# A modulated linear layer and a GRU over 256 steps: steps written out, one fp32 bulk product a step, gate biases as operands

## The chip, the cores and the metric

The kernel runs on one core of one Trainium2 chip. The metric is device time in microseconds of one execution, the median of several. The core's engines are TensorE (PE; its weight loads are shown as PEld), VectorE (DVE), ScalarE (ACT), GpSimd (POOL) and SyncE (SP, which only issues DMAs here).

## The reference

```python
# x: (8, 256, 256) = batch, step, channel; cond: (8, 256); all fp32
ys = cond / sqrt(256)
d = rsqrt(einsum('bi,io->bo', ys * ys, w_mod * w_mod) + 1e-8)
x1 = x + einsum('bsi,io->bso', x * ys[:, None, :], w_mod) * d[:, None, :]
Xz, Xr, Xh = x1 @ Wxz.T + bxz, x1 @ Wxr.T + bxr, x1 @ Wxh.T + bxh
H = cond
for t in range(256):
    Z = sigmoid(Xz[t] + H @ Whz.T + bhz)
    R = sigmoid(Xr[t] + H @ Whr.T + bhr)
    H_tilda = tanh(Xh[t] + (R * H) @ Whh.T + bhh)
    H = Z * H + (1 - Z) * H_tilda
    Y[t] = H @ Whq.T + bhq
return x1 + Y
```

The bias and recurrent weights are scaled up (Whr by 50, bxr and bhr by 64), so the recurrence is sensitive to rounding and the kernel keeps fp32 accuracy by splitting operands.

## The kernel before

Channels lie on the 128 partitions, in KC = 2 chunks; the free dimension is step times batch (B = 8). The gates are R, Z, G (G is the tanh). A recurrent product is made of bf16 parts: the fp32 recurrent weights are split once into three bf16 parts (`w_part`), and h and r*h are split each step into three parts by VectorE (`split_h`, L318 to L328, and L420 to L430: own word, then rest, then rest of the rest, each a subtraction that waits for the one before). A gate of a step is 24 products of 128x128 by 8 columns (`gate_products`, L571: six weight and operand parts, for two chunks in and two out); gate Z is 12 products by 24 columns.

One step t, in the order of each engine's queue:
- TensorE (L605 to L626): gate R's 24 products as parts of h come; gate Z's 12; one bulk product; gate G's 24 products as parts of r*h come; five more bulk products.
- ScalarE (L296 to L306): two sigmoids of R, one for each chunk (L298, PSUM to PSUM, into `r_bank` and `z_bank`); Z's sigmoid, as 1 - Z (L301); two tanh (L304); a copy that seeds the next step's Z sum (L286).
- VectorE (L419 to L451): r*h for both chunks (L421), its splits (L425, L429), the sum of Z's parts (L433), in some steps the output (`finish`, L405, steps 4 and 5 of a block) or `take_z` (L357, steps 10 and 11); two scans that make the new h (L448); its splits.

Bulk work is what does not hang on h of the same step: 16 steps are a block, and during a block TensorE makes the output projection of the block before (`out`, 24 products of 128 columns, in steps 0 to 3) and the input projections of the next block (`in`, 72 products for Z, R and G). Each is six bf16 products (`PRODUCTS`, L480) of weight parts by operand parts; 96 for 16 steps, six a step. The parts of x1, w_in and w_out are made by GpSimd (L244 to L270): it splits the weights between its sums of x1, and x1 in 16 pieces (L264 to L270). The biases of R and G enter as matrix products as well: `bias_rows` in bf16 parts against `ones`, one more product in each of steps 8 to 15 (`in_bias`, L485; `BIAS_AT`, L505). VectorE makes the parts of `bias_rows` before the recurrence (L380 to L387). The first block's input projections are fp32 products straight from x1 and w_in (`in_tile`, L466), as is the last output projection (`out_tile`, L473); the program traces an fp32 product as two records.

The steps stand in a hardware loop on each engine: four bodies of 64 steps (`Fori(0, ITERS)`, L227, L292, L413, L597), with semaphore values that come from registers.

Before the recurrence: x, the weights and cond are loaded; VectorE scales x (L342), TensorE makes the linear layer in four groups (L462), VectorE multiplies by d (L352, `modulate`), GpSimd adds x (L252).

## Time and profile before

| | us |
|---|---|
| median of 3 runs | 712.47 (712.17 to 713.28) |
| span of the profiled execution | 711.9 |
| TensorE busy | 672.9 (95%) |
| VectorE busy | 471.0 (66%) |
| ScalarE busy | 215.8 (30%) |
| GpSimd busy | 43.8 (6%) |

```profile
PE   5878999999969999999997999999996999999998
DVE  4887666666746667676664766667664676767665
ACT  2012333332322333333332333333332333333332
POOL 3784000000000000000000000000000000000000
L535 PE MATMUL chunk_bank<-hidden,w_part 128*128 128x8 bf16 x6144 | 210.9, 173 | 13.6 <-issue 10.7
L518 PE MATMUL y_bank<-hidden,w_out 128*128 128x128 bf16 x192 | 67.3, 352 | 0.0
```

The first four lines are the page's second part: the span in 40 slices, the busy share of each engine in tenths. The last two are groups of instructions: line, engine, operation, output and inputs, shapes, count, then busy time, mean ns of one, and idle time before them with what ended it. Matmuls overlap, so their durations add up to more than their time; times between starts say more. TensorE is busy nearly everywhere, with a dip at three places (slices 12, 22 and 31) and in the first 60 us.

### The profile page before, as it was taken

Reading aid. Unit: us, or ns where it says so; the run is one execution under the profiler, and the core shown is the slowest. Engines: PE = TensorE matmul, PEld = TensorE weight load, DVE = VectorE, ACT = ScalarE, POOL = GpSimd, SP = SyncE. Lnnn points to the kernel's source line nnn. Section 1 sums busy time; section 2 is a strip of 40 time slices with the busy share of each in tenths; the row PEclk is TensorE's granted clock in tenths of the full one; section 3 lists DMA queues with packets and bytes.
Section 4 is the critical chain, followed back from the end, with each engine's and each line's share of the span. In section 5 each row is a group of like instructions: output and inputs, shape, how many; then the busy total and the mean of one; then the engine's idle time right before and its main releaser. Section 6 shows DMA issues by size and latency. Waiting matters only on the chain.

```text
span 711.9 us, 40676 instructions
## 1 busy us (share of the span) xinstructions
PE 672.9 (95%) x17100; PEld 619.7 (87%) x17100; DVE 471.0 (66%) x3690; ACT 215.8 (30%) x1543; POOL 43.8 (6%) x53
## 2 busy tenths in 40 slices
PE   5878999999969999999997999999996999999998
PEld 3467999999969999999986999999995999999997
DVE  4887666666746667676664766667664676767665
ACT  2012333332322333333332333333332333333332
POOL 3784000000000000000000000000000000000000
PEclk9955555555555555555555555555555555555555
DMA  7000000000000000000000000000000000000000
GB/s 247 1 2 11 4 11 5 11 5 4 12 7 11 4 4 12 3 12 4 11 6 5 12 3 12 4 11 5 8 8 6 12 4 11 5 4 12 3 11 11
DMA packets 7034, 9.45 MB, mean 13 GB/s; under 512 B 848, under 2 KB 5200, under 8 KB 6832
## 3 DMA queue, kind: packets, MB, share of 16 engines
q1 hardware_dynamic: 6288, 6.17, 2.6%
q8 instruction: 142, 2.33, 1.3%
q14 instruction: 60, 0.49, 0.2%
q10 hardware_dynamic: 544, 0.46, 0.2%
HBM read 4.40 MB, written 2.23 MB: 9 GB/s over the span
## 4 chain that ended last, share of the span: by engine, by line
PE 90%; DVE 5%; issue 3%; DMA 1%; ACT 1%; DVEq 0%; SPq 0%; ACTq 0%
PE chunk_bank L535 45%; PE z_rec_bank L535 15%; PE chunk_bank L526 12%; PE y_bank L518 9%; PE z_bank L526 6%; DMA x<-x_cm 1%; PE chunk_bank L487 1%; DVE xs L342 1%; DVE hidden L448 1%; PE chunk_bank L462 1%; DVE r_hidden L425 1%; DVE lin L352 0%; PE r_bank L462 0%; DVE bias_rows L383 0%; DVE hidden L322 0%
## 5 line engine op out<-in xcount | busy, mean ns | idle before, releaser
L535 PEld LDWEIGHTS chunk_bank<-hidden,w_part 128*128 128x128 bf16 x6144 | 194.7, 104 | 45.2 <-issue 11.5
L535 PE MATMUL chunk_bank<-hidden,w_part 128*128 128x8 bf16 x6144 | 210.9, 173 | 13.6 <-issue 10.7
L535 PE MATMUL chunk_bank<-r_hidden,w_part 128*128 128x8 bf16 x6144 | 208.7, 169 | 3.4 <-DVE r_hidden L429 2.9
L535 PEld LDWEIGHTS chunk_bank<-r_hidden,w_part 128*128 128x128 bf16 x6144 | 199.8, 106 | 4.3 <-DVE r_hidden L429 3.2
L535 PE MATMUL z_rec_bank<-hidden,w_part 128*128 128x24 bf16 x3072 | 148.9, 201 | 7.1 <-issue 7.1
L448 DVE TENSOR_TENSOR_SCAN hidden<-scan_mul,hidden 128x24 f32<-128x24 f32 x512 | 84.1, 205 | 90.2 <-ACT hidden L304 87.8
L535 PEld LDWEIGHTS z_rec_bank<-hidden,w_part 128*128 128x128 bf16 x3072 | 123.9, 112 | 7.4 <-issue 7.4
L421 DVE TENSOR_TENSOR r_hidden<-r_bank,hidden 128x8 f32<-128x8 f32 x256 | 42.6, 166 | 129.7 <-ACT r_bank L298 129.7
L301 ACT ACTIVATE scan_mul<-z_pre 128x16 f32<-128x16 f32 x256 | 57.3, 224 | 209.1 <-DVE z_pre L433 209.1
L298 ACT ACTIVATE r_bank<-chunk_bank 128x8 f32<-128x8 f32 x256 | 41.5, 162 | 244.3 <-PE chunk_bank L535 244.3
L304 ACT ACTIVATE hidden<-chunk_bank 128x8 f32<-128x8 f32 x512 | 74.2, 183 | 0.6 <-PE chunk_bank L535 0.6
L429 DVE TENSOR_TENSOR r_hidden<-r_hidden 128x8 f32<-128x8 f32 x512 | 73.9, 173 | 0.0
L425 DVE TENSOR_TENSOR r_hidden<-r_hidden 128x8 f32<-128x8 f32 x512 | 73.1, 171 | 0.0
L322 DVE TENSOR_TENSOR hidden<-hidden 128x8 f32<-128x8 f32 x514 | 73.0, 174 | 0.0
L326 DVE TENSOR_TENSOR hidden<-hidden 128x8 f32<-128x8 f32 x514 | 73.0, 174 | 0.0
L526 PE MATMUL chunk_bank<-x_rest,w_in 128*128 x256 | 67.7, 306 | 0.0
L518 PE MATMUL y_bank<-hidden,w_out 128*128 128x128 bf16 x192 | 67.3, 352 | 0.0
L433 DVE TENSOR_REDUCE z_pre<-z_rec_bank 128x16 f32<-128x64 f32 x256 | 55.5, 217 | 6.6 <-PE z_rec_bank L535 6.6
L518 PE MATMUL y_bank<-hidden,w_out_rest 128*128 128x128 bf16 x192 | 55.3, 349 | 0.0
L526 PE MATMUL chunk_bank<-x,w_in_rest 128*128 x256 | 50.6, 286 | 0.0
L286 ACT ACTIVATE z_rec_bank<-z_in 128x16 f32<-128x16 f32 x256 | 47.4, 185 | 0.0
L328 DVE COPY hidden<-hidden 128x16 f32<-128x16 f32 x257 | 45.1, 175 | 0.0
(74 smaller groups left out, 622.8 us busy)
## 6 DMA issues: line engine op xcount, KB each, us to landing
out_cm<-result SPq DMA_DIRECT2D x17, 128.0 KB, 2.2
x<-x_cm SPq DMA_DIRECT2D x4, 512.0 KB, 9.5
w_rec<-w_rec_cm SPq DMA_DIRECT2D x1, 768.0 KB, 8.4
w_in<-w_in_cm SPq DMA_DIRECT2D x1, 768.0 KB, 10.1
w_mod<-w_mod_cm ACTq DMA_DIRECT2D x1, 256.0 KB, 3.0
w_out<-w_out_cm SPq DMA_DIRECT2D x1, 256.0 KB, 9.2
bias_rows<-gate_bias ACTq DMA_DIRECT2D x1, 192.0 KB, 3.1
cond<-cond_cm SPq DMA_DIRECT2D x1, 8.0 KB, 2.5
```

What stands on the lines that cost most here:

```text
L286: nc.scalar.activation(z_rec_bank[:, 0:KC * Z_GROUPS * B].rearrange("p (m g b) -> p m g b", m=KC, g=Z_GROUPS)[:, :, PARTS, :], z_in[:, par ...
L301: nc.scalar.activation(scan_mul[:, :, 2::3], z_pre[:, :, :], ACT.Sigmoid, scale=-1.0)
L304: nc.scalar.activation(hidden[:, k, (s - 1) % SLOTS, 3:3 + PART:3], pre(p, G, k, j, j + 1), ACT.Tanh).then_inc(g_ready[k], 1)
L322: nc.vector.tensor_tensor(h_word(k, slot, 1), h_word(k, slot), h_parts(k, slot, 0, 1), ALU.subtract).then_inc(h_rest[k], 1)
L326: nc.vector.tensor_tensor(h_word(k, slot, 2), h_word(k, slot, 1), h_parts(k, slot, 1, 2), ALU.subtract).then_inc(h_rest2[k], 1)
L425: nc.vector.tensor_tensor(r_hidden[:, k, 1, :], r_hidden[:, k, 0, :], rh_parts(k, 0, 1), ALU.subtract).then_inc(rh_rest[k], 1)
L429: nc.vector.tensor_tensor(r_hidden[:, k, 2, :], r_hidden[:, k, 1, :], rh_parts(k, 1, 2), ALU.subtract).then_inc(rh_rest2[k], 1)
L433: nc.vector.tensor_reduce(z_pre[:, :, :], z_rec_bank[:, 0:KC * Z_GROUPS * B].rearrange("p (m g b) -> p m b g", m=KC, g=Z_GROUPS), axis=myb ...
L448: nc.vector.tensor_tensor_scan(hidden[:, k, s % SLOTS, 0:PART], scan_mul[:, k, :], hidden[:, k, before, 2:2 + PART], 0.0, ALU.mult, ALU.ad ...
L518: mm = nc.tensor.matmul(y_bank[:, m * BC:(m + 1) * BC], W_OUT[wp][:, k, cols], h_parts(k, slice((1 - p) * BLOCK, (2 - p) * BLOCK), part, p ...
L526: mm = nc.tensor.matmul(pre(1 - p, gate, m, 0, BLOCK), W_IN[wp][:, gate, k, cols], X1[part][:, k, bass.ds((n + 2) * BC, BC)], start=first ...
L535: return nc.tensor.matmul(cols, w_part[wp][:, gate, k, m * P:(m + 1) * P], moving, start=first, stop=True, skip_group_check=True)
```

## The change

- The loops are gone: all 256 steps are written out on every engine, with constant semaphore values.
- The input and output projections in the recurrence are fp32 products, one tile a step behind gate G (`bulk(n, j)`): steps 0 to 3 of a block the output projection, 4 to 7 Z's, 8 to 11 R's, 12 to 15 G's input projection. The first block makes no outputs and the last no inputs.
- No part of x1, w_in, w_out or the bias rows is made any more; GpSimd only makes d and sums x1. The zero-filled margins of x1 go, and the memsets for them.
- The biases of R and G are summed once by four fp32 products of the bias rows (two partitions) with `ones`, ahead of the linear layer on TensorE, copied to SBUF (`gate_bias_cm`) and given to the sigmoid and tanh as their bias operand, one value a partition.
- `take_z` moves from steps 10 and 11 to steps 8 and 9. There are 16 stores in place of 17.

```diff
-        w_in, w_in_rest, w_in_rest2 = (sb(name, [P, 3, KC, C]) for name in ("w_in", "w_in_rest", "w_in_rest2"))
-        w_out, w_out_rest, w_out_rest2 = (sb(name, [P, KC, C]) for name in ("w_out", "w_out_rest", "w_out_rest2"))
+        w_in = sb("w_in", [P, 3, KC, C])
+        w_out = sb("w_out", [P, KC, C])
         w_rec = sb("w_rec", [P, 3, KC, C])
         w_rec_rest = sb("w_rec_rest", [P, 3, KC, C])
...
+        bias_rows = sb("bias_rows", [2, 2, C])
+        ones = sb("ones", [2, 1])
+        gate_bias_cm = sb("gate_bias_cm", [P, 2, KC])
         z_bx_bh = sb("z_bx_bh", [P, 2, KC])
         bias_z = sb("bias_z", [P, KC])
         z_in = sb("z_in", [P, 2, KC, BLOCK, B])
...
-                if i == 0:
-                    pool.wait_ge(ld_wout, 16)
-                    split_weight(w_out, w_out_rest, w_out_rest2, 1)
-                if i == 2:
-                    pool.wait_ge(ld_win, 16)
-                    split_weight(w_in, w_in_rest, w_in_rest2, 2)
-            pool.wait_ge(x1_ready, 1 + GROUPS)
-            with pool.Fori(0, NB) as n:
-                cols = bass.ds((n + 2) * BC, BC)
-                nc.gpsimd.tensor_tensor(x1_rest[:, :, cols], x1[:, :, cols], high(x1[:, :, :])[:, :, cols],
-                                        ALU.subtract).then_inc(x1_own, 1)
-                pool.wait_ge(x1_own, n + 1)
-                nc.gpsimd.tensor_tensor(x1_rest2[:, :, cols], x1_rest[:, :, cols], high(x1_rest[:, :, :])[:, :, cols],
-                                        ALU.subtract).then_inc(x1_parts, 1)
...
+            act.dma_start(bias_rows[:, :, :], gate_bias[0:2, :, :]).then_inc(ld_bias, 16)
             act.dma_start(z_bx_bh[:, :, :], z_bias).then_inc(ld_zbias, 16)
...
-            with act.Fori(0, ITERS) as it:
-                for s in range(BODY):
-                    t = it * BODY + s
-                    p, j = s // BLOCK % 2, s % BLOCK
-                    for k in range(KC):
-                        act.wait_ge(pre_r[k], t + 1)
-                        nc.scalar.activation(r_gate[k], pre(p, R, k, j, j + 1),
-                                             ACT.Sigmoid).then_inc(r_ready[k], 1)
-                    act.wait_ge(pre_z, t + 1)
-                    nc.scalar.activation(scan_mul[:, :, 2::3], z_pre[:, :, :], ACT.Sigmoid, scale=-1.0)
-                    for k in range(KC):
-                        act.wait_ge(pre_g[k], t + 1)
-                        nc.scalar.activation(hidden[:, k, (s - 1) % SLOTS, 3:3 + PART:3], pre(p, G, k, j, j + 1),
-                                             ACT.Tanh).then_inc(g_ready[k], 1)
-                    seed_z((s + 1) // BLOCK % 2, (s + 1) % BLOCK)
+            act.wait_ge(bias_ready, 2)
+
+            for t in range(T):
+                p, j = t // BLOCK % 2, t % BLOCK
+                for k in range(KC):
+                    act.wait_ge(pre_r[k], t + 1)
+                    nc.scalar.activation(r_gate[k], pre(p, R, k, j, j + 1), ACT.Sigmoid,
+                                         bias=gate_bias_cm[:, 0, k:k + 1]).then_inc(r_ready[k], 1)
+                act.wait_ge(pre_z, t + 1)
+                nc.scalar.activation(scan_mul[:, :, 2::3], z_pre[:, :, :], ACT.Sigmoid, scale=-1.0)
+                for k in range(KC):
+                    act.wait_ge(pre_g[k], t + 1)
+                    nc.scalar.activation(hidden[:, k, (t - 1) % SLOTS, 3:3 + PART:3], pre(p, G, k, j, j + 1), ACT.Tanh,
+                                         bias=gate_bias_cm[:, 1, k:k + 1]).then_inc(g_ready[k], 1)
...
-            nc.vector.memset(ones[:, :], 1.0)
+            nc.vector.memset(ones[:, :], 1.0).then_inc(bias_ready, 1)
...
-            dve.wait_ge(ld_bias, 16)
-            for group in (64, 32):
-                rows = bias_rows[group:group + 32, :, :]
-                own(nc.vector.tensor_tensor(rows, rows, high(rows), ALU.subtract))
             modulate(1)
             scale_x(3)
-            rows = bias_rows[64:96, :, :]
-            nc.vector.tensor_tensor(rows, rows, high(rows), ALU.subtract).then_inc(bias_ready, 1)
+            dve.wait_ge(bias_summed, 1)
+            nc.vector.tensor_copy(gate_bias_cm[:, :, :], z_rec_bank[:, KC * B:KC * B + 2 * KC]
+                                  .rearrange("p (g k) -> p g k", g=2)).then_inc(bias_ready, 1)
...
-            PRODUCTS = ((0, 0), (1, 0), (2, 0), (0, 1), (1, 1), (0, 2))
-            W_IN = [high(w[:, :, :, :]) for w in (w_in, w_in_rest, w_in_rest2)]
-            X1 = [high(x[:, :, :]) for x in (x1, x1_rest, x1_rest2)]
-            W_OUT = [high(w[:, :, :]) for w in (w_out, w_out_rest, w_out_rest2)]
-
-            def in_bias(parity, gate, m, steps):
-
-                return nc.tensor.matmul(pre(parity, gate, m, steps.start, steps.stop),
-                                        high(bias_rows[:, :, :])[:, gate // 2, m * P:(m + 1) * P],
-                                        ones[:, 0:(steps.stop - steps.start) * B], start=False, stop=True,
-                                        skip_group_check=True)
...
-            BIAS_AT = dict(zip(range(BLOCK - 8, BLOCK), [(gate, m, half) for m in range(KC) for gate in (R, G)
-                                                         for half in HALVES]))
-
-            def bulk(at, n, p):
-
-                what, gate, m, k, i = BULK[at]
-                wp, part = PRODUCTS[i]
-                cols = slice(m * P, (m + 1) * P)
-                first = k == 0 and i == 0
-                last = k == KC - 1 and m == KC - 1 and i == 5
-                if what == "out":
-                    if at == 0:
-                        pe.wait_ge(bulk_parts, 1)
-                    mm = nc.tensor.matmul(y_bank[:, m * BC:(m + 1) * BC], W_OUT[wp][:, k, cols],
-                                          h_parts(k, slice((1 - p) * BLOCK, (2 - p) * BLOCK), part, part + 1),
-                                          start=(first and m == 0), stop=True, skip_group_check=True)
-                    if last:
-                        mm.then_inc(y_ready, 1)
-                else:
-                    if gate == R and first and m == 0:
-                        pe.wait_ge(x1_parts, n + 1)
-                    mm = nc.tensor.matmul(pre(1 - p, gate, m, 0, BLOCK), W_IN[wp][:, gate, k, cols],
-                                          X1[part][:, k, bass.ds((n + 2) * BC, BC)],
-                                          start=first and (gate == R or (gate == Z and m == 0)),
-                                          stop=True, skip_group_check=True)
-                    if gate == Z and last:
+            def bulk(n, j):
+
+                p = n % 2
+                m, k = j % 4 // KC, j % KC
+                if j < 4:
+                    if n > 0:
+                        mm = out_tile(1 - p, m, k)
+                        if j == 3:
+                            mm.then_inc(y_ready, 1)
+                elif n + 1 < NB:
+                    if j == 4:
+                        pe.wait_ge(x1_ready, 1 + (n + 1) * GROUPS // NB)
+                    mm = in_tile(n + 1, 1 - p, (Z, R, G)[j // 4 - 1], m, k)
+                    if j == 7:
                         mm.then_inc(z_ready, 1)
...
+            pe.wait_ge(ld_bias, 16)
+            pe.wait_ge(bias_ready, 1)
+            for gate in range(2):
+                for k in range(KC):
+                    at = KC * B + gate * KC + k
+                    mm = nc.tensor.matmul(z_rec_bank[:, at:at + 1], bias_rows[:, gate, k * P:(k + 1) * P], ones[:, :],
+                                          start=False, stop=True, skip_group_check=True)
+            mm.then_inc(bias_summed, 1)
...
             for gate in (Z, R, G):
-                if gate == R:
-                    pe.wait_ge(bias_ready, 1)
                 for m in range(KC):
                     for k in range(KC):
                         mm = in_tile(0, 0, gate, m, k)
-                    if gate != Z:
-                        in_bias(0, gate, m, slice(0, BLOCK))
...
-            with pe.Fori(0, ITERS) as it:
-                for s in range(BODY):
-                    t = it * BODY + s
-                    p, j = s // BLOCK % 2, s % BLOCK
-                    n = it * (BODY // BLOCK) + s // BLOCK
-                    before = (s - 1) % SLOTS
...
-                    bulk(6 * j, n, p)
-                    if j in BIAS_AT:
-                        in_bias(1 - p, *BIAS_AT[j])
-
-
-                    gate_products(G, t, p, j, rh_parts, rh_ready, r_ready[1], rh_rest, rh_rest2, pre_g)
-
-
-                    for i in range(1, 6):
-                        bulk(6 * j + i, n, p)
+            for t in range(T):
+                p, j, n = t // BLOCK % 2, t % BLOCK, t // BLOCK
...
+                                     h_parts(k, before, 0, PARTS), m == 0 and k == 0 and wp == 0)
+                mm.then_inc(rec_z, 1)
+
+
+                gate_products(G, t, p, j, rh_parts, rh_ready, r_ready[1], rh_rest, rh_rest2, pre_g)
+
+
+                bulk(n, j)
```

## Rows read from the trace of the kernel before

**Rows 1.** The page: TensorE's granted clock in 40 slices; the chain that ended last.

```profile
PEclk9955555555555555555555555555555555555555
...
PE 90%; DVE 5%; issue 3%; DMA 1%; ACT 1%; DVEq 0%; SPq 0%; ACTq 0%
```

**Rows 2.** ScalarE in order of time: start us, duration us, operation, idle before.

```profile
300.71 0.16 ACT L298 ACTIVATE r_bank<-chunk_bank 128x8 f32<-128x8 f32 x1 [1.16 <-PE chunk_bank L535]
...
303.48 0.16 ACT L298 ACTIVATE r_bank<-chunk_bank 128x8 f32<-128x8 f32 x1 [1.17 <-PE chunk_bank L535]
...
313.03 0.16 ACT L298 ACTIVATE r_bank<-chunk_bank 128x8 f32<-128x8 f32 x1 [0.86 <-PE chunk_bank L535]
```

**Rows 3.** All engines in order of time within one step.

```profile
303.68 0.17 DVE L421 TENSOR_TENSOR r_hidden<-r_bank,hidden 128x8 f32<-128x8 f32 x1 [0.70 <-ACT r_bank L298]
...
304.52 0.22 ACT L301 ACTIVATE scan_mul<-z_pre 128x16 f32<-128x16 f32 x1 [0.77 <-DVE z_pre L433]
304.54 0.10 PEld L526 LDWEIGHTS z_bank<-x,w_in 128*128 128x128 bf16 x1
...
304.64 0.29 ACT L304 ACTIVATE hidden<-chunk_bank 128x8 f32<-128x8 f32 x2
...
304.85 0.32 DVE L448 TENSOR_TENSOR_SCAN hidden<-scan_mul,hidden 128x24 f32<-128x24 f32 x2
...
305.12 0.73 PEld L535 LDWEIGHTS chunk_bank<-hidden,w_part 128*128 128x128 bf16 x24
```

**Rows 4.** In order of time, the end: last sigmoid of R, last output projection.

```profile
704.72 0.16 ACT L298 ACTIVATE r_bank<-chunk_bank 128x8 f32<-128x8 f32 x1 [0.86 <-PE chunk_bank L535]
...
706.58 2.04 PE L475 MATMUL y_bank<-hidden,w_out 128*128 128x128 f32 x8
```

**Rows 5.** ScalarE in order of time: the first step, the ninth and the tenth.

```profile
34.63 0.16 ACT L298 ACTIVATE r_bank<-chunk_bank 128x8 f32<-128x8 f32 x1
34.70 0.16 ACT L298 ACTIVATE z_bank<-chunk_bank 128x8 f32<-128x8 f32 x1
...
65.91 0.16 ACT L298 ACTIVATE r_bank<-chunk_bank 128x8 f32<-128x8 f32 x1 [0.86 <-PE chunk_bank L535]
...
68.36 0.16 ACT L298 ACTIVATE r_bank<-chunk_bank 128x8 f32<-128x8 f32 x1 [0.86 <-PE chunk_bank L535]
```

**Rows 6.** ScalarE in order of time around the first loop end.

```profile
203.68 0.16 ACT L298 ACTIVATE r_bank<-chunk_bank 128x8 f32<-128x8 f32 x1 [0.86 <-PE chunk_bank L535]
...
214.78 0.16 ACT L298 ACTIVATE r_bank<-chunk_bank 128x8 f32<-128x8 f32 x1 [1.16 <-PE chunk_bank L535]
```

**Rows 7.** Waits: who waited for what, us in total, times, longest.

```profile
PE chunk_bank L535 <- issue: 10.7, 3, 3.7
```

**Rows 8.** In order of time, before the recurrence and in its first steps.

```profile
4.62 1.85 PE L462 MATMUL z_rec_bank<-ys_sq,w_mod_sq 128*128 128x8 f32 x8 [4.62 <-DVE w_mod_sq L335]
...
10.04 3.39 PE L462 MATMUL r_bank<-xs,w_mod 128*128 128x512 f32 x4 [3.58 <-DVE xs L342]
...
10.68 0.17 DVE L371 MEMSET ones<- 96x128 bf16 x1
...
18.85 3.08 DVE L383 TENSOR_TENSOR bias_rows<-bias_rows 32x512 f32<-32x512 f32 x2
...
30.26 2.50 POOL L252 TENSOR_TENSOR x<-lin,x 128x512 f32<-128x512 f32 x2 [3.62 <-DVE lin L352]
...
35.52 2.80 DVE L429 TENSOR_TENSOR r_hidden<-r_hidden 128x8 f32<-128x8 f32 x2
```

**Rows 9.** VectorE in order of time: two with an SBUF operand, two without.

```profile
32.80 0.36 DVE L400 TENSOR_SCALAR z_rec_bank<-z_bank,bias_z 128x8 f32<-128x8 f32 x2
34.83 0.17 DVE L421 TENSOR_TENSOR r_hidden<-r_bank,hidden 128x8 f32<-128x8 f32 x1 [1.66 <-ACT r_bank L298]
34.91 0.16 DVE L421 TENSOR_TENSOR r_hidden<-z_bank,hidden 128x8 f32<-128x8 f32 x1
```

**Rows 10.** Groups of instructions: the scan, busy us, mean ns of one.

```profile
L448 DVE TENSOR_TENSOR_SCAN hidden<-scan_mul,hidden 128x24 f32<-128x24 f32 x512 | 84.1, 205 | 90.2 <-ACT hidden L304 87.8
```

## What the change will do to the time

> **What bounds the kernel now.** I read the page first: its clock line and its chain that ended last. The granted clock is 0.9 to 1.0 of 2.4 GHz in the first slice and its lower level, 1.2 GHz, in all later ones; the chain lies on TensorE for 90% of the span [rows 1]. That looks like a kernel whose end is set by how much TensorE has to do. The second view, ScalarE's order of time, puts a doubt on it. The first sigmoid of gate R marks a step. Steps that hold the output projection take 2.77 us (300.71 to 303.48); the four behind them take 9.55 us, 2.388 each [rows 2]. The same twelve recurrent groups run in both, so 0.38 us of bulk work shows in the first kind. Does bulk work show in the second kind too? The third view, all engines within one such step, says hardly [rows 3]: sigmoid R at 303.48, its product with h at 303.68 (+0.20), then TensorE's gate G and its tanh at 304.64 (+0.96), the scan at 304.85 (+0.21), TensorE's gate R at 305.12 (+0.27) and, 24 products as in G, the next sigmoid another 0.74 later. The sum is 2.38: the step is a closed ring of latencies, each link waiting only for the one before. TensorE's bulk products just fill its two holes in that ring. So 2.388 us is the floor of a step when bulk work costs nothing, and whatever lengthens a link is paid 256 times.
>
> **The change part by part.**
>
> *The bulk products.* Six bf16 products a step become one fp32 product behind gate G; one of the six stood ahead of G. The trace has fp32 products of 128 columns at the lower clock: the last output projection, 4 tiles (8 records) in 2.04 us, 0.51 a tile, first tile included [rows 4]. The hole behind G runs from the first bulk weight load, 304.54, to gate R's, 305.12 [rows 3]: 0.58 us. A tile of 0.43 to 0.56 fits. So steps of 2.77 fall to 2.388 (64 such, 0.38 each, about 24 us), and those with a bias product, 2.45 (65.91 to 68.36) [rows 5], fall as well (128, 0.06 each, 8 us). If the fp32 tile hangs over, it costs at most 0.02 a step, 5 us; with a longer ring (below) the hole grows and it hangs over nothing. The hole ahead of G stays empty: TensorE waits there for the product with h, as it does now. A lower load on TensorE can't take its clock below the level that it has in the whole recurrence.
>
> *The steps written out.* The loop has four bodies of 64 steps. At the first loop end, 203.68 to 214.78 is 11.10 us for two steps of 2.45 and 2.77: 5.9 us too many [rows 6]; there are three such ends, and the list of waits puts just three idle times of TensorE's `chunk_bank` products down to "issue", the longest 3.7 us [rows 7]. Inside a body 64 steps run straight with none, so I take straight text as free: 18 us go. Register arithmetic goes as well; it lies beside the ring: nothing.
>
> *The splits on GpSimd.* From the first sigmoid (34.63) to the ninth (65.91) is 31.28 us, where four steps of 2.77 and four of 2.388 make 20.63: 10.65 us too many. In that stretch GpSimd splits x1 and w_in, and two short subtractions of VectorE last 2.80 us [rows 5, 8]. All of that is removed but for one thing: GpSimd's last x1 sum (two halves, 2.50 us for the one at 30.26 [rows 8]) now falls on the first step. I take 1.3 us, one half, between 0 (it ends in time) and 2.5 (both block VectorE).
>
> *Before the recurrence.* VectorE loses three splits of `bias_rows`, 3.08 us for two, so 4.6, which stand ahead of its modulate and scale work, that is on the path [rows 8]. TensorE gets four fp32 products (8 records) and two waits, for the bias rows and for `ones`, ahead of its linear products: 32 fp32 records are queued behind them, and the modulation waits for those. `ones` is written at 10.68 + 0.17, against 10.04 for the first linear product; 8 records of the same kind took 1.85 us [rows 8]: 10.85 + 1.85 = 12.7, so the linear products start 2.6 us late. Followed through VectorE's order the first sigmoid comes at 32.2 in place of 34.63: the 4.6 us saved less about 2.2 of the delay. Bounds: 31 (the delay is absorbed by load times) and 34.6 (nothing gained). VectorE's wait for `bias_summed` and ScalarE's for `bias_ready` are over by then. 12 in_tiles lose four bias products; that is in it.
>
> *The bias as operand.* Before, sigmoid and tanh carry a constant zero; now each reads a [128, 1] operand from SBUF. Nothing in ScalarE's rows shows such an operand, and both lie on the ring. Call its price p. VectorE shows one: two `tensor_scalar` with `bias_z` on 128x8 take 0.36 us together; two `tensor_tensor` of that size, 34.83 to 34.91 + 0.16, take 0.24 [rows 9]. A pair is a spacing and a duration, so an operand adds 0.06 to each there. VectorE's overlap of two in a row is 0.17 - 0.08 = 0.09 at most, ScalarE's is 0.16 - 0.07 = 0.09 (34.63, 34.70 [rows 5]). Bounds: 0 (the read hides in the wait) and 0.11 (a tanh, 0.18, less the same 0.07: the most that two of ScalarE's instructions can be overlapping). I take 0.09, the overlapped part of ScalarE's own instruction: a further read in series can't be overlapped. 0.06 is another engine's.
>
> On the ring p counts twice, in sigmoid and in tanh: 0.18. The second instruction of each pair starts 0.07 + p = 0.16 after the first instead of 0.11 (0.29 for two tanh, less 0.18 for one [rows 3]). Behind it hang, in VectorE's order, the splits of r*h, the sum of z, z's sigmoid (304.52 [rows 3]) and then, 0.12 later, tanh: the closest that these two stand anywhere, so this branch is as late as G's products, and its delay goes through: +0.05. Behind the second tanh hangs the second scan, now 0.12 after the first (0.32 for both [rows 3], less 0.20 for one [rows 10]), then 0.16: +0.04, through the splits of h to gate R's last products, which have no slack either. Step: 2.388 + 0.18 + 0.09 = 2.658.
>
> The Trainium skill, "ScalarE: Activation LUTs", section "What ACT_TABLE_LOAD costs", speaks against this change: each [128,1] pointer operand adds about 93 ns to an ACTIVATE whose scale and bias are otherwise immediates. By that figure, an estimate, with 4 x 0.003 more, the step would be 2.670 and the time 722. No row of this trace shows it on ScalarE.
>
> *The sum.* First sigmoid 32.2, + 1.3 for the last x1 sum, + 255 steps, + 7.2 from the last sigmoid (704.72 [rows 4]) to the end of the span (711.9), which the change leaves as it is. 40.7 + 255 x 2.658 = 718.5. The median of the runs is 712.47, 0.6 above this execution's span: 719.1.
>
> **The rivals.** T = 41.3 + 255 x step; it equals 712.5 at a step of 2.632. With both followers late the step is 2.388 + 2p + (0.07 + p - 0.11) + (0.07 + p - 0.12): the sign turns at p = 84 ns, 6 below what I took.
> (1) p as taken, followers late: 719. p from 0.084 to 0.096 gives 712 to 725, the bounds of the start 2 us more.
> (2) p = 0.09, but the second of a pair starts as now, since its read runs beside the first: step 2.568, 696 (690 to 703). For it: the engines overlap a good part of two in a row already. Against: VectorE's pair spreads by as much as it gets longer.
> (3) p as on VectorE, 0.06: 2.388 + 0.12 + 0.02 + 0.01 = 2.538, 688 (683 to 693). For it: it is the one row with such an operand.
> (4) The other side, faster by most: the operand is read while the instruction waits for its semaphore, p = 0. Then only what is removed counts: 650, with an fp32 tile hanging over 655. For it: both instructions wait on TensorE for 0.8 us and more; against: VectorE's priced pair had its input ready, yet took longer.
> (5) Slower still: p = 0.11 gives a step of 2.738 and 739; or the written-out text stalls as at the loop ends, so that this part doesn't do what it says and its 18 us stay: 737. The stall-free 64 steps speak against it.
>
> **How the numbers follow.** Chances: (1) 0.50, (2) 0.13, (3) 0.14, (4) 0.14, (5) 0.09. The forecast is (1), 719, its own range 712 to 727. Leaving out (4) and most of (5) gives 679 to 729 for 8 in 10. About 0.2% (1.4 us) is what a measurement of this kernel can tell from no change. Slower: 0.41 of (1) and all of (5), 0.50. Same: 0.04, near the lower edge of (1). Faster: (2), (3), (4) and the lower corner of (1), 0.05: 0.46.
>
> **What the new profile would show.** Steps of one length, all 16 of a block alike, no "issue" idle time, GpSimd idle from about 33 us. Mean of gate R's sigmoids 0.25 instead of 0.16, of tanh 0.27 instead of 0.18; if they stay, (4). Spacing of the two sigmoids 0.16 against 0.11: between (1) and (2). TensorE idle ahead of gate G and ahead of gate R; if the fp32 product runs up to gate R's first weight load, it hangs over and the bulk part is wrong. First sigmoid near 32. The clock at its lower level throughout. Wrong most easily: p, of which each 10 ns is 10 us.

## The result and the profile after

| | before | after |
|---|---|---|
| median of 4 runs, us | 712.76 (712.17 to 713.28) | 718.59 (717.49 to 719.65) |
| ratio | | 1.0074, 95% interval 1.0056 to 1.0093 |
| span of the profiled execution | 711.9 | 716.7 |

The change makes the kernel slower by 5.8 us, 0.7%, and the forecast was 719. The first view is the page of the changed kernel: its span, the busy time of each engine, the clock line and the chain that ended last (its first lines). They answer to [rows 1].

```profile
span 716.7 us, 37165 instructions
...
PE 695.5 (97%) x15920; PEld 618.0 (86%) x15920; DVE 476.6 (67%) x3684; ACT 266.1 (37%) x1539; POOL 14.8 (2%) x14
...
PEclk9955555555555555555555555555555555555555
...
PE 93%; DVE 3%; ACT 2%; DMA 1%; issue 0%; SPq 0%; DVEq 0%; ACTq 0%
```

TensorE has 1180 products fewer and yet is busy longer, GpSimd has gone from 43.8 us to 14.8, and the chain still says TensorE. ScalarE has gained 50 us of busy time. The groups of instructions by line say where (busy us, mean ns of one):

```profile
L264 ACT ACTIVATE hidden<-chunk_bank,gate_bias_cm 128x8 f32<-128x8 f32 x512 | 108.7, 266 | 0.0
L258 ACT ACTIVATE r_bank<-chunk_bank,gate_bias_cm 128x8 f32<-128x8 f32 x256 | 62.0, 242 | 220.3 <-PE chunk_bank L451 220.3
L261 ACT ACTIVATE scan_mul<-z_pre 128x16 f32<-128x16 f32 x256 | 57.1, 223 | 196.6 <-DVE z_pre L389 196.6
```

A sigmoid of gate R lasts 242 ns where it lasted 0.16 us [rows 2]; z's sigmoid, which has no bias operand, is as it was (0.22). The third view is one step in order of time, all engines; [rows 3] is its counterpart.

```profile
303.90 0.24 ACT L258 ACTIVATE r_bank<-chunk_bank,gate_bias_cm 128x8 f32<-128x8 f32 x1 [0.86 <-PE chunk_bank L451]
304.06 0.23 ACT L258 ACTIVATE z_bank<-chunk_bank,gate_bias_cm 128x8 f32<-128x8 f32 x1
304.17 0.17 DVE L377 TENSOR_TENSOR r_hidden<-r_bank,hidden 128x8 f32<-128x8 f32 x1 [0.47 <-ACT r_bank L258]
304.33 0.17 DVE L377 TENSOR_TENSOR r_hidden<-z_bank,hidden 128x8 f32<-128x8 f32 x1
...
304.81 0.22 DVE L389 TENSOR_REDUCE z_pre<-z_rec_bank 128x16 f32<-128x64 f32 x1
305.06 0.22 ACT L261 ACTIVATE scan_mul<-z_pre 128x16 f32<-128x16 f32 x1 [0.77 <-DVE z_pre L389]
...
305.10 0.77 PE L422 MATMUL z_bank<-x,w_in 128*128 128x128 f32 x2
305.18 0.42 ACT L264 ACTIVATE hidden<-chunk_bank,gate_bias_cm 128x8 f32<-128x8 f32 x2
305.48 0.36 DVE L402 TENSOR_TENSOR_SCAN hidden<-scan_mul,hidden 128x24 f32<-128x24 f32 x2 [0.45 <-ACT hidden L264]
...
305.74 0.79 PEld L451 LDWEIGHTS chunk_bank<-hidden,w_part 128*128 128x128 bf16 x24 [0.16 <-DVE hidden L402]
305.74 0.88 PE L451 MATMUL chunk_bank<-hidden,w_part 128*128 128x8 bf16 x24
...
306.54 0.24 ACT L258 ACTIVATE r_bank<-chunk_bank,gate_bias_cm 128x8 f32<-128x8 f32 x1 [0.86 <-PE chunk_bank L451]
```

From sigmoid to sigmoid it is 2.64 us here. All 255 steps lie between 2.63 and 2.66: the kinds of 2.388, 2.45 and 2.77 are gone, and the mean is 2.650. The fp32 product stands in the hole behind gate G. Its weight loads are over 0.16 us before those of gate R, which wait for the scan, and gate R's first product starts together with its weight load (305.74). In the list of waits (us in total, times, longest) that wait is the new line, and there is no wait on "issue" for a recurrent product any more [rows 7]. The second line is ScalarE's one long wait, before its first sigmoid:

```profile
PEld chunk_bank L451 <- DVE hidden L402: 47.0, 255, 0.6
...
ACT L258 <- PE chunk_bank L451: 17.2, 1, 17.2
```

So TensorE's weight loads now stand idle twice a step, for the scan ahead of gate R (47.0 us in sum) and for r*h ahead of gate G (29.0 us by the page). The page's 97% hides that: the durations of products overlap, and their ends are modelled. What bounds the kernel is the ring, longer by 0.26 us; the experiments below show it.

### The profile page after: what moved, and what is told of

It is laid out like the page before. It is cut to its first block, busy times and chain, and to the rows that moved or that the text cites. A ratio compares the mean times of both kernels' runs of the same rounds, so it can differ in the third digit from the quotient of the medians.

```text
span 716.7 us, 37165 instructions
## 1 busy us (share of the span) xinstructions
PE 695.5 (97%) x15920; PEld 618.0 (86%) x15920; DVE 476.6 (67%) x3684; ACT 266.1 (37%) x1539; POOL 14.8 (2%) x14
## 4 chain that ended last, share of the span: by engine, by line
PE 93%; DVE 3%; ACT 2%; DMA 1%; issue 0%; SPq 0%; DVEq 0%; ACTq 0%
PE chunk_bank L451 55%; PE z_rec_bank L451 15%; PE chunk_bank L422 11%; PE y_bank L428 6%; PE z_bank L422 5%; DMA x<-x_cm 1%; PE r_bank L415 1%; DVE r_hidden L377 1%; PE y_bank L415 1%; ACT r_bank L258 1%; DVE xs L303 0%; ACT scan_mul L261 0%; DVE hidden L402 0%; PE chunk_bank L415 0%; DVE r_hidden L381 0%
## 5 line engine op out<-in xcount | busy, mean ns | idle before, releaser
L451 PE MATMUL chunk_bank<-hidden,w_part 128*128 128x8 bf16 x6144 | 223.1, 174 | 7.5 <-DVE hidden L402 7.5
L451 PE MATMUL chunk_bank<-r_hidden,w_part 128*128 128x8 bf16 x6144 | 218.6, 170 | 1.4 <-DVE r_hidden L377 1.4
L402 DVE TENSOR_TENSOR_SCAN hidden<-scan_mul,hidden 128x24 f32<-128x24 f32 x512 | 93.7, 208 | 100.5 <-ACT hidden L264 100.5
L258 ACT ACTIVATE r_bank<-chunk_bank,gate_bias_cm 128x8 f32<-128x8 f32 x256 | 62.0, 242 | 220.3 <-PE chunk_bank L451 220.3
L264 ACT ACTIVATE hidden<-chunk_bank,gate_bias_cm 128x8 f32<-128x8 f32 x512 | 108.7, 266 | 0.0
L422 PE MATMUL chunk_bank<-x,w_in 128*128 128x128 f32 x256 | 94.9, 478 | 0.0
L422 PEld LDWEIGHTS chunk_bank<-x,w_in 128*128 128x128 f32 x256 | 62.2, 304 | 0.0
L258 ACT ACTIVATE z_bank<-chunk_bank,gate_bias_cm 128x8 f32<-128x8 f32 x256 | 59.6, 233 | 0.0
L428 PE MATMUL y_bank<-hidden,w_out 128*128 128x128 f32 x128 | 48.5, 484 | 0.7 <-DVE hidden L402 0.7
L422 PE MATMUL z_bank<-x,w_in 128*128 128x128 f32 x128 | 47.6, 478 | 0.3 <-issue 0.3
```

The lines of the kernel that those rows point to most:

```text
L258: nc.scalar.activation(r_gate[k], pre(p, R, k, j, j + 1), ACT.Sigmoid, bias=gate_bias_cm[:, 0, k:k + 1]).then_inc(r_ready[k], 1)
L264: nc.scalar.activation(hidden[:, k, (t - 1) % SLOTS, 3:3 + PART:3], pre(p, G, k, j, j + 1), ACT.Tanh, bias=gate_bias_cm[:, 1, k:k + 1]).th ...
L402: nc.vector.tensor_tensor_scan(hidden[:, k, t % SLOTS, 0:PART], scan_mul[:, k, :], hidden[:, k, before, 2:2 + PART], 0.0, ALU.mult, ALU.ad ...
L422: return nc.tensor.matmul(pre(parity, gate, m, 0, BLOCK), w_in[:, gate, k, m * P:(m + 1) * P], x1[:, k, n * BC:(n + 1) * BC], start=first, ...
L428: return nc.tensor.matmul(y_bank[:, m * BC:(m + 1) * BC], w_out[:, k, m * P:(m + 1) * P], h_word(k, slice(parity * BLOCK, (parity + 1) * B ...
L451: return nc.tensor.matmul(cols, w_part[wp][:, gate, k, m * P:(m + 1) * P], moving, start=first, stop=True, skip_group_check=True)
```

## The experiments

Each is compared with the kernel before on the same chip (713.4 to 714.5 there). Medians over the 255 steps of each trace, us from the first sigmoid of gate R, give the ring; this table is worked out from the traces and carries most of what follows. "R" is the first weight load of gate R.

```
                        2nd sigm  2nd r*h  z sum  z sigm  tanh   2nd tanh  2nd scan  R      step
before, 2.39 kind       0.110     0.304    0.789  1.040   1.165  1.272     1.507     1.643  2.392
after                   0.165     0.430    0.917  1.165   1.287  1.448     1.746     1.848  2.649
no operand              0.107     0.300    0.786  1.035   1.158  1.256     1.489     1.626  2.409
no operand, two tiles   0.111     0.306    0.791  1.040   1.163  1.262     1.496     1.633  2.385
sigmoid only            0.166     0.432    0.917  1.167   1.288  1.387     1.620     1.757  2.541
tanh only               0.111     0.305    0.791  1.040   1.163  1.319     1.617     1.721  2.522
chunk 0 only            0.165     0.357    0.837  1.088   1.229  1.394     1.660     1.796  2.542
chunk 1 only            0.113     0.387    0.872  1.123   1.245  1.341     1.647     1.711  2.554
```

### Is it the operand?

```diff
-  activation(r_gate[k], pre(p, R, k, j, j + 1), Sigmoid, bias=gate_bias_cm[:, 0, k:k + 1])
+  activation(r_gate[k], pre(p, R, k, j, j + 1), Sigmoid, bias=0.0)
-  activation(hidden[...], pre(p, G, k, j, j + 1), Tanh, bias=gate_bias_cm[:, 1, k:k + 1])
+  activation(hidden[...], pre(p, G, k, j, j + 1), Tanh, bias=0.0)
```

> The changed kernel, with an immediate 0.0 in place of the bias column in each of the four activations of a step. What it leaves out: the biases of gates R and G (their sums are still made). Theory of the ring (the operand alone lengthened the step from 2.39 to 2.65 us): the step falls back to 2.39, so the first sigmoid at 33.6, 255 steps of 2.39 = 609.5, a tail of 7.4 and 1.9 outside the span give 652.4; range 649 to 656. Rival (the one fp32 tile per step, or the steps written out, hold the step up, the operand being only beside it): the step stays above 2.55 and the time above 693. Between the two: each 0.01 us of the step that is still there is 2.6 us, so 660 would mean that the tile hangs over by 0.03 per step.

Measured: 656.7 us (656.2 to 658.0), ratio 0.9196 (0.9179 to 0.9214), step 2.409. The groups:

```profile
L264 ACT ACTIVATE hidden<-chunk_bank 128x8 f32<-128x8 f32 x512 | 72.3, 179 | 0.0
L258 ACT ACTIVATE r_bank<-chunk_bank 128x8 f32<-128x8 f32 x256 | 41.5, 162 | 227.4 <-PE chunk_bank L451 227.4
```

The sigmoid falls from 242 to 162 ns, the tanh from 266 to 179 (means over both chunks), the step by 0.240, and 0.240 x 255 = 61 of the 62 us go. The operand is the whole of the loss; every other part together is worth 56 to 58 us. The median is 0.7 above the expected range: 0.02 a step is left against 2.388, and the experiment with two tiles says of what.

### Which operand, and through whom?

One half of the edit at a time: operands on the sigmoids alone, on the tanh alone, on chunk 0 alone, on chunk 1 alone (`bias=... if k == 0 else 0.0`).

> The changed kernel with the bias column in the sigmoids of gate R only; the tanh take an immediate 0.0. What it leaves out: the bias of gate G. Median times from the first sigmoid of a step in the trace after less those of before put 0.081 us into the tanh operand, 0.041 into what follows it (second scan, splits of h), 0.083 into the sigmoid operand and 0.055 into what follows that. If the two operands act one after the other on the ring: the step is 2.651 - 0.083 - 0.055... counted from R's sigmoid to the z sigmoid the sigmoid's share is 0.125 (1.040 to 1.165), and the gap ahead of the next sigmoid (0.055) belongs to the tanh, through h's splits and the products that wait for them; so 2.392 + 0.125 = 2.52, 255 x 2.52 + 42.9 = 685. Rival (each operand costs its own duration only and the rest comes from elsewhere): 2.392 + 0.081 = 2.47, 673. Rival (the two hide behind each other, one alone costs nothing or all): 652 or 718.

Measured: 691.1 us in one run, step 2.541, so +0.132 over no operand. Expected was 2.52.

> The changed kernel with the bias column in the tanh of gate G only; the sigmoids of gate R take an immediate 0.0. What it leaves out: the bias of gate R. The tanh's share of the ring by the medians is 0.134 (z sigmoid to the next sigmoid of R: 1.352 before, 1.486 after): step 2.392 + 0.134 = 2.53, 255 x 2.53 + 42.9 = 688. With a_sigmoid_only the two excesses over a_no_operand should add up to that of the changed kernel (0.26 us a step). Rival (duration only): 2.47, 673.

Measured: 686.6 us in one run, step 2.522, +0.113; expected 2.53. The two add up: 0.132 + 0.113 = 0.245 against 0.240 for both. The theory of two prices in series on one ring holds, and the theories of a bare duration (2.47) and of mutual hiding (2.39 or 2.65) fall.

The traces have a cleaner sum. The first four steps and those of the last block from its fifth on hold no bulk product in any kernel of the change. Their medians are 2.380 without operands, 2.510 with the sigmoids' alone, 2.522 with the tanh's alone and 2.650 with both: 0.130 + 0.142 = 0.272 against 0.270. So over a step free of bulk work the tanh's operand is the dearer one. The steps with an fp32 product are 0.03 longer without operands and with the sigmoids' alone, and no longer than the others once the tanh has its operand.

> The changed kernel with the bias column only in the activations of chunk 0 of both gates; those of chunk 1 take an immediate 0.0. What it leaves out: the biases of chunk 1. It tells duration from followers: chunk 0's product, scan and splits are ahead of the others, chunk 1's activation starts later by what chunk 0's takes. If an operand costs the ring its duration on the first activation and the second one's operand makes the followers later (0.041 + 0.055): the step is 2.392 + 0.163 = 2.56, time 695 or a little less. If the second's operand costs nothing, 718. If the ring runs through chunk 1 alone and the first's operand is hidden, 652 to 670.

Measured: 692.4 us in one run, step 2.542, +0.133, a little under the 2.56 expected.

> The changed kernel with the bias column only in the activations of chunk 1 of both gates; those of chunk 0 take an immediate 0.0. What it leaves out: the biases of chunk 0. The measured steps are 2.409 us with no operand, 2.542 with the operands of chunk 0 alone, 2.649 with all four. If the price of a step is the sum of what each activation costs: 2.409 + (2.649 - 2.542) = 2.516, 255 x 2.516 and 43 make 684.6. If the second operands cost anything only when the first ones have pushed the second activation back: 2.41 to 2.45, 658 to 668.

Measured: 693.5 us in one run, step 2.554, +0.145: not the 0.107 of an additive price, and not a small one. The two chunks overlap, 0.133 + 0.145 = 0.278 against 0.240. ScalarE's rows of these two kernels, first chunk 0 only, then chunk 1 only:

```profile
304.61 0.24 ACT L258 ACTIVATE r_bank<-chunk_bank,gate_bias_cm 128x8 f32<-128x8 f32 x1 [0.90 <-PE chunk_bank L451]
304.77 0.15 ACT L258 ACTIVATE z_bank<-chunk_bank 128x8 f32<-128x8 f32 x1
305.70 0.22 ACT L261 ACTIVATE scan_mul<-z_pre 128x16 f32<-128x16 f32 x1 [0.78 <-DVE z_pre L389]
```

```profile
303.88 0.16 ACT L258 ACTIVATE r_bank<-chunk_bank 128x8 f32<-128x8 f32 x1 [0.86 <-PE chunk_bank L451]
304.00 0.24 ACT L258 ACTIVATE z_bank<-chunk_bank,gate_bias_cm 128x8 f32<-128x8 f32 x1
305.00 0.22 ACT L261 ACTIVATE scan_mul<-z_pre 128x16 f32<-128x16 f32 x1 [0.77 <-DVE z_pre L389]
```

The operand of chunk 0 moves the start of the second sigmoid from 0.11 to 0.165 (and that one, without an operand, lasts 147 ns in place of 162); that of chunk 1 makes the second one longer by 0.08. In the table the z sigmoid follows the second product r*h and not the first: 2nd r*h +0.057, z sigmoid +0.053 with chunk 0; +0.087 and +0.088 with chunk 1; +0.130 and +0.130 with both. So up to the tanh the ring of the changed kernel runs over the second sigmoid, VectorE's splits, the z sum and z's sigmoid: 0.058 of spacing plus 0.071 of duration (162 to 233 ns). With chunk 0 only, the second product r*h stands behind the first one instead: it starts 0.083 after it, as close as two such products stand in [rows 9] (0.08), and 0.045 after the end of the second sigmoid, where the other kernels have 0.032. It is the branch that the prediction called a follower. The tanh stands 0.12 behind the z sigmoid in six of the seven kernels of the change; in the seventh, chunk 0 only, it is 0.141, and there the tanh starts 37 ns after the last of gate G's products that it needs, as the sigmoids do after gate R's. So there the branch through gate G's products is the later one. With all operands or with none that distance is 44 ns: the two branches are within 0.01 of each other.

### Does the fp32 product hang over?

Of a block's sixteen products two are left.

```diff
-                if j < 4:
-                    if n > 0:
+                if j < 4:
+                    if n > 0 and j == 3:
...
-                elif n + 1 < NB:
+                elif n + 1 < NB and j == 7:
```

> As the changed kernel without operands, and of the sixteen fp32 tiles of a block (input projections and output) only two are left, at steps 3 and 7. What it leaves out: the biases of R and G, and most of the projections. If one fp32 tile of 0.9 us per step fits into the wait of gate G's products (the prediction's reading, 0.02 us of hang-over at most): the same step as without operands, 2.39, and the time within 1 us of it (652). Rival (the tile delays gate R's weights or the clock): shorter by 0.02 to 0.06 us a step, 5 to 15 us. It also shows the granted clock with PE less busy: if the clock's level follows PE's being busy, its level may fall or rise, and the time with it, though the ring's waits are semaphores and VectorE's latencies.

Measured: 652.4 us in one run, step 2.385, and 29 steps of 2.42. By the profiled executions it is 4.6 us less than without operands (656.96), so the expected "within 1 us" was wrong: the product costs 0.024 a step where there is no operand, and 0.029 by the steps without a product in the kernel without operands itself (2.380 against 2.409). These two rows are from the kernel without operands:

```profile
303.16 0.76 PEld L451 LDWEIGHTS chunk_bank<-hidden,w_part 128*128 128x128 bf16 x24
303.18 0.83 PE L451 MATMUL chunk_bank<-hidden,w_part 128*128 128x8 bf16 x24
```

The weights of gate R are ready and its first product starts 0.02 later, behind the fp32 product; in the changed kernel weight load and product both start at 305.74. In steps without a product it starts 0.004 after its weights. The hole behind gate G, 1.626 - 1.053 = 0.573 by medians without operands, is too short by that 0.02. With the tanh's operand, which holds the scan back, it is 0.66, and the product costs nothing: the changed kernel's steps are 2.65 with and without one. The clock line of the kernel with two products is 9, 9, 6 and then 5 in all further slices, the same as that of the kernel without operands and with all its products, though TensorE is busy 84% of the span in place of 97.

### The loops alone, and the operand alone

The kernel before with each `Fori` a Python loop (the edit on ScalarE is shown); and, in another that keeps its loops, the kernel before with operands, the biases summed by four fp32 products as in the changed kernel, and neither bias products nor splits of `bias_rows`:

```diff
-            with act.Fori(0, ITERS) as it:
+            for it in range(ITERS):
```

> The kernel before with its loops written out and nothing else changed: the bias products, the bf16 products of the bulk and GpSimd's splits stay. By the prediction's count three loop ends of 5.9 us go: 712.5 - 17.7 = 694.8; range 693 to 696.5. It also tells whether the time outside the span (0.6 us in the run of before, 1.85 in all runs of the changed kernel) comes with the written-out text: then 695.5 and a difference of 1.9 between run and span. Rival (the ends overlap other work, or their cost returns elsewhere): above 700.

Measured: 695.9 us (695.2 to 696.8), ratio 0.9755 (0.9737 to 0.9773), so 17.5 us less, within the expected range. After the sixth step none is longer than 2.77.

> The kernel before, loops and bf16 products of the bulk kept, with the change's bias columns as operands of sigmoid and tanh in place of its bias products: the full computation. Theory of the ring: the operand costs the same 0.26 us in a step where nothing else holds it up, about 192 steps of four in four blocks (50 us), and between 0.08 and 0.26 in the 64 steps in which products of the output stand ahead of gate R (5 to 17 us): 712.5 + 55 to 67 = 767 to 780. The bias products that go (four a block) lay in the hole ahead of gate G, where they cost the ring at most 0.01 each: less than 1.3 us. Rival (the operand costs what it does only with the fp32 tile behind it): within 10 us of before.

Measured: 760.1 us (758.8 to 761.2), ratio 1.0653 (1.0631 to 1.0675), 46.7 us more. The steps behind the ones with the output are 2.65, as in the changed kernel, so the operand costs the same beside bf16 bulk products; those with the output are 2.82. My expectation was 7 to 20 us too high by a slip in the count: 128 of the 192 steps stood at 2.45 [rows 5] and not at 2.39, and gain only 0.20. With that, 64 x 0.26 + 128 x 0.20 + 64 x 0.05 = 45.

### GpSimd's splits

The changed kernel with GpSimd's subtractions put back, into buffers that nobody reads:

```diff
+                        for _ in range(2):
+                            gpsimd.tensor_tensor(to, w[...], w[...], ALU.subtract)
...
+            for n in range(NB):
+                for _ in range(2):
+                    gpsimd.tensor_tensor(spare2[:, :, :], x1[:, :, cols], x1[:, :, cols], ALU.subtract)
```

> The changed kernel with GpSimd's splits of the weights and of x1 put back, on buffers that nobody reads: the full computation. In the kernel before the first steps were longer than the later ones by 10.65 us in sum, and the prediction put that down to these splits (they share a port with VectorE or slow it). If they do: the changed kernel's first steps get longer by 8 to 11 us and the time is 727 to 730. Rival (the excess came from loop or code loading of the first steps): no more than 1 us, 718.6 to 719.6.

Measured: 732.3 us in one run, 13.7 above the changed kernel and 2.3 above the expected range. The first step is 7.38, the next five 4.23, all others 2.65; the fifth ends when GpSimd does. One of the five, VectorE in order of time, and GpSimd's row for that stretch:

```profile
41.23 0.17 DVE L396 TENSOR_TENSOR r_hidden<-r_bank,hidden 128x8 f32<-128x8 f32 x1 [0.47 <-ACT r_bank L277]
41.39 0.17 DVE L396 TENSOR_TENSOR r_hidden<-z_bank,hidden 128x8 f32<-128x8 f32 x1
41.47 0.66 DVE L400 TENSOR_TENSOR r_hidden<-r_hidden 128x8 f32<-128x8 f32 x2
42.09 0.67 DVE L404 TENSOR_TENSOR r_hidden<-r_hidden 128x8 f32<-128x8 f32 x2
42.68 0.21 DVE L408 TENSOR_REDUCE z_pre<-z_rec_bank 128x16 f32<-128x64 f32 x1
...
43.63 0.64 DVE L302 TENSOR_TENSOR hidden<-hidden 128x8 f32<-128x8 f32 x2
44.23 0.67 DVE L306 TENSOR_TENSOR hidden<-hidden 128x8 f32<-128x8 f32 x2
```

```profile
39.29 22.50 POOL L247 TENSOR_TENSOR spare<-x 128x256 f32<-128x256 f32 x32
```

Four pairs of subtractions take 0.64 to 0.67 where they take 0.28 or 0.29 in the changed kernel: 4 x 0.39 = 1.56, the 1.58 that the step is longer. The products with `r_bank` or `z_bank` (PSUM) and the sum of z are untouched. Taken singly, each pair holds one long subtraction. It starts while one of GpSimd runs, lasts 0.56 to 0.59 and ends 21 to 28 ns after it (42.034 and 42.055, 42.735 and 42.758, 44.164 and 44.192, 44.876 and 44.901): it waits for it to end. The row of the kernel before in which two subtractions last 2.80 [rows 8] is the same thing: it stands beside one of GpSimd's on `w_in_rest` that lasts 2.76 (35.54 to 38.30).

The Trainium skill, "SBUF — State Buffer", section "SBUF: two separate sides", says so: a VectorE instruction with two SBUF inputs and a GpSimd instruction that reads SBUF exclude each other for the whole instruction. The trace agrees with both halves of it, that the subtractions are held and that those with one input in PSUM are not.

### A version with what the runs left standing

The changed kernel with the biases back on TensorE, as four bf16 products of 128 columns a block ahead of gate G, and the parts of the bias rows made by VectorE ahead of its first scaling of x, in place of the four fp32 products; and the same with the table load moved.

```diff
+            def in_bias(parity, gate, m):
+                return tensor.matmul(pre(parity, gate, m, 0, BLOCK),
+                                     high(bias_rows)[:, gate // 2, m * P:(m + 1) * P], ones[:, :], start=False, stop=True)
+            BIAS_AT = {11: (R, 0), 12: (G, 0), 13: (R, 1), 14: (G, 1)}
...
+                if n + 1 < NB and j in BIAS_AT:
+                    in_bias(1 - p, *BIAS_AT[j])
                 gate_products(G, t, p, j, rh_parts, rh_ready, r_ready[1], rh_rest, rh_rest2, pre_g)
```

> The changed kernel, the full computation, with the biases back on TensorE: immediates in the four activations, and four bf16 products of 128 columns a block ahead of gate G's products, as the kernel before has them; the steps written out, the one fp32 tile per step and no splits on GpSimd stay. By the ring: the step of the changed kernel without operands, 2.41 us (measured), as the bias products lie in the 0.4 us in which TensorE waits for the splits of r*h; 255 x 2.41 and 43 make 657.5; range 655 to 660. Rival (the bias products delay gate G in their 60 steps by 0.1 us, since TensorE issues in order and gate G's first weights stand behind them): 663.

Measured: 657.2 us (655.6 to 657.9), ratio 0.9206 (0.9186 to 0.9226), step 2.410. The bias products cost nothing that shows (2.42 in three of their four steps, where the others are 2.41).

```diff
+            scalar.activation(warm[:, :], bq[:, :], Sigmoid)
             scalar.activation(w_part[1][:, :, :, :], w_rec_rest[:, :, :, :], Copy)
...
-            act.wait_ge(bias_ready, 2)
```

> As c_bias_products, with a dummy sigmoid on a small loaded tensor ahead of the weight parts on ScalarE, whose output nobody reads: the load of ScalarE's tables for sigmoid (1.28 us, 32.30 to 33.58 in the trace of the changed kernel, behind the wait for gate R's first products) then comes before that wait. Theory (this load is on the path of the first step, and hides the contention with GpSimd's last x1 sum): 0.5 to 1.3 us less than c_bias_products, 656.2 to 657. Rival (the load is made again at the first real sigmoid, the Copy in between changing the tables): the same time, and a table load still at 32 to 33 us.

Measured: 655.5 us (655.2 to 656.4), ratio 0.9182 (0.9165 to 0.9200), the fastest full computation here, 8.2% below the kernel before, and 1.7 us below the kernel with bias products where 0.5 to 1.3 were expected. ScalarE before its first sigmoid, first in the kernel with bias products, then with the dummy:

```profile
30.95 1.28 ACT L259 ACT_TABLE_LOAD   x1 [14.50 <-PE chunk_bank L464]
32.24 0.16 ACT L259 ACTIVATE r_bank<-chunk_bank 128x8 f32<-128x8 f32 x1
```

```profile
30.28 0.16 ACT L263 ACTIVATE r_bank<-chunk_bank 128x8 f32<-128x8 f32 x1 [12.83 <-PE chunk_bank L468]
```

The load is off the path, and what it hid shows: the first step grows from 2.39 to 2.79, as GpSimd's last x1 sum, over at 31.29, now falls on VectorE's splits:

```profile
30.75 0.65 DVE L390 TENSOR_TENSOR r_hidden<-r_hidden 128x8 f32<-128x8 f32 x2
```

```profile
26.34 4.95 POOL L230 TENSOR_TENSOR x<-lin,x 128x512 f32<-128x512 f32 x4 [2.89 <-DVE lin L326]
```

The first sigmoid now stands 0.10 behind the end of the last product that it needs, where it stood 1.38 behind: 1.28 less, and 0.4 of it is given back in the first step. Counted from VectorE's first scaling of x, which in these traces begins between 7.3 and 8.8, the first sigmoid is 1.5 earlier. The medians differ by 1.7, with intervals of the ratios that overlap: the sign is sure only from the trace.

## Why the prediction was right, point by point

**The ring.** Right, and it is what made the forecast. Without operands and nearly without bulk work the step is 2.385 in a kernel whose TensorE idles 16% of the span; 2.388 was taken as the floor.

**The operand.** The likeliest case held; the one term that was mis-sized in it is p, with 0.09 for a measured 0.080 (sigmoid, 162 to 242 ns) and 0.081 (sigmoid) and 0.084 (tanh) by medians on the ring. At p = 0.08 with the prediction's own formula the step is 2.388 + 0.16 + 0.04 + 0.03 = 2.618 and the time 3.6 us less than before: p was the most likely term to be wrong, and it was wrong by enough to turn the sign. What held the sign is that the followers cost more than their formula gives at that p. Before to after: the first sigmoid and what hangs on the second +0.122 up to the tanh (0.14 said), the tanh and its followers +0.135 up to the next sigmoid (0.13 said); in sum 0.257 for 0.270. Two sigmoids start 0.165 apart and two tanh 0.16, as was said (0.16); but at p = 0.08 the formula has 0.15. So p was 0.01 too high and the part of the spacing beyond p 0.01 to 0.015 too low, twice over, and the two cancel but for 0.01. That they cancel is luck: nothing in the prediction ties one to the other, and its own chances had the sign at 0.50 to 0.46. The rows of the first step say how the formula came to be off. There, behind the table load told of below, gate R's products have been done for 1.3 us when the sigmoids start, so nothing but ScalarE spaces them. Without operands, then in the changed kernel:

```profile
34.25 0.16 ACT L258 ACTIVATE r_bank<-chunk_bank 128x8 f32<-128x8 f32 x1
34.32 0.16 ACT L258 ACTIVATE z_bank<-chunk_bank 128x8 f32<-128x8 f32 x1
```

```profile
33.60 0.24 ACT L258 ACTIVATE r_bank<-chunk_bank,gate_bias_cm 128x8 f32<-128x8 f32 x1
33.77 0.23 ACT L258 ACTIVATE z_bank<-chunk_bank,gate_bias_cm 128x8 f32<-128x8 f32 x1
```

They stand 0.073 and 0.165 apart. So the operand adds 0.092 to the closest spacing and 0.080 to the duration, and the formula has one p for both. Rival (2) had the spacing unchanged at 0.11, rival (3) had p at 0.06: both fall by these rows. Rival (4), a read hidden in the wait, is excluded by the row: gate R's products end 37 ns before the sigmoid starts in both kernels, and it then lasts 80 ns longer.

The Trainium skill, "ScalarE: Activation LUTs", section "What ACT_TABLE_LOAD costs", gives about 93 ns for such an operand. This case's rows have 80 (sigmoid) and 87 (tanh) in duration; by its figure, as the prediction estimated from it, the time was to be 722, and 718.6 were measured.

**The bulk product.** Right in the changed kernel: it costs nothing, and the kinds of 2.45 and 2.77 are gone. The bound of 0.02 for the hang-over without operands was just passed (0.024 to 0.029). The clock line was misread: the granted clock is 0.9 or more in the first two of the 40 slices, to about 35 us, and not in the first alone [rows 1]. It is at its lower level in the recurrence all the same, so no term of the sum moves.

**The loops.** 18 us said, 17.5 measured. What the time at a loop end consists of is open: TensorE and ScalarE stand idle there on "issue", and ScalarE loads its tables again at each of the three ends, off the path at the first, where TensorE's products are later still (208.86):

```profile
207.71 1.28 ACT L298 ACT_TABLE_LOAD   x1 [2.45 <-issue]
```

**The splits.** 10.65 us said. Put back into the changed kernel they cost 13.7. The cause is shown; that the size is larger because GpSimd subtracts there in one stretch without long gaps was not tried.

**Before the recurrence: two steps failed and cancelled.** The first sigmoid was to come at 32.2, and 1.3 us were to be added for GpSimd's last x1 sum in the first step. It came at 33.60 and the first step is 2.63, with no addition. In order of time, TensorE, ScalarE and GpSimd:

```profile
31.52 0.78 PE L451 MATMUL chunk_bank<-hidden,w_part 128*128 128x8 bf16 x24
...
32.30 1.28 ACT L258 ACT_TABLE_LOAD   x1 [17.23 <-PE chunk_bank L451]
33.60 0.24 ACT L258 ACTIVATE r_bank<-chunk_bank,gate_bias_cm 128x8 f32<-128x8 f32 x1
```

```profile
28.75 4.94 POOL L227 TENSOR_TENSOR x<-lin,x 128x512 f32<-128x512 f32 x4 [2.90 <-DVE lin L313]
```

Gate R's products start about where the working had them, and end at 32.3. Then ScalarE loads the tables for sigmoid, and that the prediction had left out. In the kernel before the load runs from 33.34 to 34.62, beside those products (33.88 to 34.66), and ends with them: its wait is for VectorE (`z_rec_bank` L400):

```profile
33.34 1.28 ACT L298 ACT_TABLE_LOAD   x1 [16.88 <-DVE z_rec_bank L400]
```

In the written-out text it stands behind the wait for the products. The kernel before with its loops written out shows that this comes with the text and not with the operands: there the products end at 34.25 and the load runs from 34.23 to 35.51. It costs 1.3 us, and in its shade GpSimd's sum, over at 33.69, disturbs nobody. The dummy sigmoid brought both back apart.

A second error is hidden there. In the changed kernel's profiled execution the first scaling of x began at 7.32, in that of before at 8.60; counted from there the first sigmoid is no earlier than before (26.3 against 26.0), where 2.4 us were promised. Of the 2.6 us that are missing the table load is 1.3. The rest seems to lie in how the biases are made ready. The kernel before with operands has that part of the change and little else of it, and keeps its loop and with it the early table load: its first sigmoid comes 25.8 after the first scaling. That is 0.2 less than in the kernel before, and not 2.4. The kernel with bf16 bias products has neither the fp32 products ahead of the linear ones nor any splits behind the scaling, and its first sigmoid comes 23.5 after it. So the four fp32 products cost some 2.8 where 2.2 were said, and the splits of `bias_rows` were worth some 3 to the path where all of the 4.6 us for which they were busy were counted. These two sizes are rough: in the seven kernels that are alike before the recurrence, the changed one among them, the first sigmoid comes between 25.1 and 26.7 after the first scaling.

**Outside the span.** 0.6 us were taken from the median less the span. In all but two of the executions here for which both are known it is between 1.7 and 2.0, in the kernel before too (713.17 and 711.4). So the profiled execution of before, with its span of 711.9, took about 713.7 by that, more than any of the three that the median was made of. The span was to be 718.5 and is 716.7; the total is right within 0.5 because these errors have opposite signs: +1.4 for the first sigmoid, -3.4 for the steps (1.3 of it the x1 sum), +0.2 for the tail, +1.3 outside. That is luck too.

## What to carry to other kernels

- In a closed ring of latencies an instruction's length is paid on every turn, whichever engine it is on and however idle that is. Moving work from a busy engine with holes in the ring (four bias products a block, at no measurable cost) onto an idle engine in it (an operand of 80 ns, twice) cost 62 us.
- Of a pair of instructions on the ring follow the second one: its start moves by the spacing and its end by the duration, and the branch that hangs on it may be the longer one.
- When a first use (tables, a lock) has been hidden beside other work, a change of text can put it behind a wait; and an execution's own time has to be known before its span is compared with a median.

## What the runs showed of the hardware that I had not expected

- A [128, 1] bias operand adds 80 ns to a sigmoid and 87 to a tanh of 128x8, and 92 to the closest spacing of two sigmoids (0.073 to 0.165, first steps without operands and of the changed kernel), so that two in a row overlap by 77 ns in place of 89. In the loop only 55 of the 92 show, since without an operand the second sigmoid starts 37 ns after its products, at 0.11, and so is held by TensorE and not by ScalarE.
- A 128x8 subtraction of VectorE in SBUF that meets one of GpSimd's in SBUF (0.63 us in the mean) waits out the rest of it: 0.55 to 0.59 for 0.16.
- ScalarE's load of the tables for sigmoid, 1.28 us, stood behind the semaphore wait of the sigmoid in all kernels without loops that had no early sigmoid, and ahead of it in both with loops, where it came again at each of the three loop ends.
